# Graph stack of attention and GAT on one core: one head in four is split to float16 and transposed by DMA, GAT logits by Prelu, orders written anew

## Chip, core and metric

The kernel runs on one core of one Trainium2 chip. The metric is the device time of one execution in microseconds (us), the median of several. The engines named are TensorE (PE in the profile; PEld are its weight loads), VectorE (DVE), ScalarE (ACT), GpSimd (POOL) and SyncE (SP, which issues every DMA of this kernel).

## What is computed

The input x is 16 batches of 512 nodes by 256 features, adj a 512 x 512 matrix of zeros and ones. Four layers follow one another, each added to its input and put through a layer norm:

```python
x = layernorm(x + L0(x, adj))   # multi-head attention: 8 heads of 32, masked by adj, softmax, times v, output projection
x = layernorm(x + L1(x, adj))   # deg * (x Wi^T + b) + adj (x Wj^T)
x = layernorm(x + L2(x, adj))   # GAT: logits = leaky(e_src[i] + e_dst[j], slope 0.2), masked, softmax, times x W
x = layernorm(x + L3(x, adj))   # as L1
```

Attention takes scores = q k^T / sqrt(32), minus infinity where adj is 0, and attn = softmax(scores) times v, per head. GAT takes Wh = x W, e_src = Wh a_src, e_dst = Wh a_dst and out = softmax(masked leaky logits) Wh.

## The kernel before

A batch has four tiles (NT) of 128 nodes and two halves (NC) of 128 features. Attention is cut into 32 **units** a batch: one head, one tile of 128 queries, all 512 keys. `unit(u)` gives tile t, head place g (0 to 3) within the half c. Eight units make a **group** (four heads, two tiles), four groups a batch. A unit goes this way:

- `scores` (L1086, PE): one float16 matmul of 512 columns, high and low halves of q and k stacked in 96 rows, into `s_ps`
- `row_max` (L845, DVE): mask added, `z` written, the row's maximum kept as `nmax`
- `exp_scores` (L665, ACT): `p` = exp(nmax - z) in float32, with the row's sum
- `transpose_p` (L1093, PE): four float32 transposes of 128 x 128 into `pt_ps`
- `evict_pt` (L676, ACT): `pt_ps` copied to `pT`, which has two sets of a group's size
- `times_v` (L1108, PE): once a group is there, in two **parts** of two key tiles k each. For each k and each of the four heads a float32 product of v (128 x 32) with pT (128 x 256) goes into the 32 rows of `o_ps` that are the head's; the four heads lie in four column strips of the array. The profile records two matmuls for each float32 product.

`p` and `z` are rings of four units (RING). Other products (q, k, v, the output, the layers' own) are float16 products of high and low halves, three for each pair (`split_pairs`), in three side banks of PSUM (L1117). Halves are made by ACT (high: a copy to float16; `qk_high`, `x_high`, `e_high` L738) and by POOL (low: the difference; `split_qk`, `split_x`, `e_low` L606). Inputs of L1 to L3 and the GAT's e are turned by DMA transposes from SP (`turn_x` L514, `turn_e` L522, each 128 x 1024 float16); `pack` (L507) issues 24 DMAs a batch that lay q and k out for the scores.

GAT: `neighbour_max` (L936, DVE) masks e_dst into `zm`; `logits` (L962, L965, DVE) makes 0.2 (zm + s) in `zs` and then the greater of that and zm + s; `exp_gat` (L732, ACT) follows, then `e_high`, `e_low`, `turn_e`, and `gat_out` on PE. A layer norm is `bn_stats` (L888), `bn_aggr`, a power on POOL (`rsqrt`) and `ln_apply` (L900, DVE).

Every engine works its own list in order. Three tables (WHEN for the middle batches, FIRST for two, LAST for three) give each step of each batch a slot; a batch has 2048 slots, the steps of a batch spread over nearly five times that, so that about five batches are in work at once. A slot is a place in the engine's order, not a time: times come from the semaphore waits in the steps. The two sets of pT let a group's products run while the next is filled, and `scores` of unit u waits for `row_max` of u-2, since `s_ps` has two banks.

Of the kernel before, what the change touches and what calls it, by code (L numbers as in the profile page):

```python
# [9 lines left out]
ALU = mybir.AluOpType  # L10
# [12 lines left out]
LAYERS = (0, 1, 2, 3)  # L23

# [4 lines left out]
    "sync": {"load_xt": [239], "pack": [2279, 2722], "load_xr": [4349], "store": [9753], "turn_x1": [5346, 5509],  # L29
             "turn_x2": [6490, 6528], "turn_e": [7045, 7079, 7233, 7234], "turn_x3": [7730, 7863]},  # L30
    "gpsimd": {"scale_xt": [611], "split_xt": [716], "split_qk": [1505, 1778, 2332, 2720], "shift_xr": [4548],
               "split_x1": [5649], "add_bias1": [6059], "split_x2": [6497], "split_x3": [8323], "add_bias3": [8524],
               "e_low": [7329, 7383, 7476, 7502], "rsqrt": [5412, 6477, 8295, 9433]},
# [8 lines left out]
    "vector": {"row_max": [2017, 2081, 2145, 2209, 2273, 2337, 2405, 2465, 2529, 2593, 2657, 2721, 2785, 2849, 2913,
               2977, 3041, 3105, 3169, 3237, 3301, 3361, 3425, 3490, 3554, 3617, 3681, 3745, 3809, 3873, 3937, 4001],
               "evict_qk": [849, 1005, 1062, 2015], "sum_inverse": [3100, 4148], "normalise": [3829, 4558], "o_low":
               [3893, 4582], "add_y0": [4693, 4758], "mean_var0": [4797], "apply0": [5012, 5099], "ax_low1": [5329,
               5370], "add_mi1": [5476, 5479], "add_mj1": [5537, 5601], "mean_var1": [5603], "apply1": [5703, 5746],
               "neighbour_max": [6312, 6330, 6346, 6393], "columns": [6166], "logit_max": [6446], "logits": [6533,
               6665, 6718, 6861], "wh_low": [6615, 6892], "add_yo": [7160, 7346], "mean_var2": [7352], "apply2":
               [7517, 7520], "ax_low3": [7874, 7940], "add_mi3": [8031, 8069], "add_mj3": [8068, 8116], "mean_var3":
               [8186], "apply3": [9061, 9373]},  # L50
    "tensor": {"scores": [2017, 2081, 2145, 2209, 2273, 2337, 2401, 2465, 2529, 2593, 2657, 2721, 2785, 2849, 2913,
               2977, 3045, 3105, 3169, 3233, 3297, 3361, 3425, 3489, 3553, 3617, 3681, 3745, 3809, 3873, 3937, 4001],
               "transpose_p": [2332, 2396, 2460, 2524, 2588, 2652, 2716, 2780, 2844, 2908, 2972, 3036, 3100, 3164,
# [8 lines left out]
        "sync": {"load_xt": [53], "pack": [3522, 3885], "load_xr": [631], "store": [9425], "turn_x1": [5928, 5990],  # L62
                 "turn_x2": [6426, 6475], "turn_e": [7409, 7634, 7729, 7787], "turn_x3": [8082, 8368]},
        "gpsimd": {"scale_xt": [28], "split_xt": [236], "split_qk": [1390, 1448, 1975, 2663], "shift_xr": [4621],
                   "split_x1": [5401], "add_bias1": [5455], "split_x2": [6622], "split_x3": [7902], "add_bias3":
                   [8166], "e_low": [6867, 7266, 7331, 7401], "rsqrt": [5218, 5930, 7864, 9407]},
        "scalar": {"exp_scores": [339, 387, 539, 614, 1103, 1263, 1286, 1440, 1508, 1916, 2199, 2459, 2563, 2584,
                   2721, 2752, 2853, 2870, 2922, 2955, 2976, 3092, 3105, 3171, 3234, 3344, 3406, 3407, 3442, 3637,
                   3666, 3762], "evict_pt": [591, 1214, 1227, 1503, 1705, 1892, 2184, 2187, 2295, 2533, 2554, 2645,
                   2677, 2815, 2919, 2969, 3009, 3022, 3112, 3127, 3201, 3270, 3306, 3403, 3536, 3545, 3639, 3656,  # L70
                   3695, 3785, 3821, 3978], "xt_high": [1], "qk_high": [189, 209, 210, 1648], "v_evict": [249, 2579],
                   "r_evict": [3550, 4117], "o_high": [3882, 4390], "x_high1": [4883], "ax_high1": [5073, 5112],
                   "x_high2": [5770], "exp_gat": [6571, 6687, 6832, 6892], "e_high": [6646, 6711, 6879, 6900],
                   "wh_high": [6465, 6751], "x_high3": [7433], "ax_high3": [7560, 7677], "other_weights": [88]},
        "vector": {"row_max": [251, 414, 748, 762, 805, 809, 872, 908, 911, 997, 1006, 1153, 1299, 1444, 1722, 1829,
                   2292, 2532, 2534, 2672, 2709, 2840, 2944, 3221, 3252, 3349, 3350, 3607, 3758, 3816, 3888, 3989],
                   "evict_qk": [56, 64, 65, 834], "sum_inverse": [3581, 4092], "normalise": [3932, 4498], "o_low":
                   [4189, 4657], "add_y0": [4844, 4900], "mean_var0": [4927], "apply0": [4998, 5017], "ax_low1":
                   [5171, 5463], "add_mi1": [5584, 5596], "add_mj1": [5623, 5675], "mean_var1": [5729], "apply1":
# [168 lines left out]
def build(nc, x, xT, adj, adjT, wts, w_gat, a_src, a_dst, b_col_in, b_out, b_layer, out):  # L248
# [10 lines left out]
    SCORE = 1.0 / DH ** 0.5 / (XS * XS)  # L259
    HALF = N // 2  # L260
    RING = 4
    assert UNITS % RING == 0

    with ExitStack() as ctx:
        def sb(name, shape, dt):
# [1044 lines left out]
```

## Time and profile before

| | |
|---|---|
| median of 3 runs (lowest, highest) | 1186.94 us (1186.91, 1189.65) |
| the profiled execution | 1186.98 us, of which the span is 1184.9 us |
| busy: PE / DVE / ACT / POOL | 1106.2 / 1052.3 / 915.2 / 525.2 us (93 / 89 / 77 / 44% of the span) |
| DMA queue of SP | 39% of 16 engines' time |

Read it from the engines' shares to the stretches: the span has a filling, a steady and an emptying part, and the profile gives the busy time of each stretch, the waits in it and the order of instructions. A matmul's end is modelled, so what one costs is read from start to start. Instructions of ACT overlap by some 0.1 us, so the same holds there.

### The profile page before, as it was taken

The numbers are of one execution on the slowest core, as the hardware profiler recorded it, in microseconds if no ns is written. First come the engines' busy times: TensorE is split into PE (matmuls) and PEld (weight loads), VectorE is DVE, ScalarE is ACT, GpSimd is POOL, SyncE is SP. The second block draws the span as 40 slices with busy tenths as digits, with TensorE's granted clock in tenths as the row PEclk, the third lists the DMA queues.
The fourth block names the chain that finished last, engine by engine and source line by source line (L and its number), as shares of the span: only waits on it lengthen the run. The fifth ranks groups of instructions, "written<-read, shape, count | busy, mean of one in ns | idle before, by whom it ended". The sixth has DMA issues, their size and how long they took to land. (4 is left out here: it accounts for less than half of the span.)

```text
span 1184.9 us, 29145 instructions
## 1 busy us (share of the span) xinstructions
PE 1106.2 (93%) x9536; PEld 789.0 (67%) x9536; DVE 1052.3 (89%) x2751; ACT 915.2 (77%) x2051; POOL 525.2 (44%) x407
## 2 busy tenths in 40 slices
PE   3899999999999999999999999999999999999754
PEld 1466676766777677677777777677777766776542
DVE  3887999999999898999999899999989999999773
ACT  3898978869888887978888797888879787878220
POOL 3214454553536354454626445453635345352522
PEclk8999999999999999999999999999999999999977
DMA  8114334443434444353434445243434424252431
GB/s 261 30 44 90 68 64 92 92 99 55 91 81 89 92 89 98 64 115 66 81 91 81 99 68 129 47 103 77 98 74 98 100 46 103 42 107 37 90 58 49
DMA packets 225716, 99.56 MB, mean 84 GB/s; under 512 B 176288, under 2 KB 220448, under 8 KB 225568
## 3 DMA queue, kind: packets, MB, share of 16 engines
q1 hardware_dynamic: 225568, 97.70, 39.0%
q8 instruction: 79, 1.29, 0.5%
q14 instruction: 69, 0.57, 0.2%
HBM read 22.15 MB, written 8.39 MB: 26 GB/s over the span
## 5 line engine op out<-in xcount | busy, mean ns | idle before, releaser
L665 ACT ACTIVATE p<-z,nmax 128x512 f32<-128x512 f32 x512 | 368.5, 721 | 33.4 <-DVE nmax L845 26.0
L845 DVE CUSTOM_DVE_ANT_0 z<-s_ps,mask 128x512 f32<-128x512 f32 x512 | 346.4, 683 | 36.8 <-issue 26.8
L676 ACT ACTIVATE pT<-pt_ps 128x512 f32<-128x512 f32 x512 | 300.0, 592 | 94.8 <-PE pt_ps L1093 90.7
L1093 PE MATMUL pt_ps<-ident,p 128*128 128x128 f32 x2048 | 309.2, 275 | 4.1 <-ACT pT L676 3.8
L1093 PEld LDWEIGHTS pt_ps<-ident,p 128*128 128x128 f32 x2048 | 240.2, 141 | 76.5 <-issue 32.5
L1086 PE MATMUL s_ps<-qkp 96*128 96x512 f16 x512 | 193.5, 384 | 15.0 <-DVE nmax L845 10.3
L601 POOL TENSOR_TENSOR x_split<-res,x_split 128x1024 f16<-128x1024 f32 x48 | 102.7, 2140 | 151.7 <-ACT x_split L713 151.7
L588 POOL TENSOR_TENSOR qk<-qk 128x512 f16<-128x512 f32 x64 | 76.4, 1194 | 174.4 <-ACT qk L689 174.1
L900 DVE TENSOR_SCALAR res<-res,mv,rstd 128x256 f32<-128x256 f32 x256 | 135.4, 580 | 15.9 <-POOL rstd L619 15.9
L1108 PE MATMUL o_ps<-pT,v 128*32 128x256 f32 x2048 | 136.0, 385 | 0.2 <-ACT pT L676 0.2
L1117 PE MATMUL side_ps<-aT,x_split 128*128 128x512 f16 x512 | 122.2, 383 | 9.8 <-POOL x_split L601 9.4
L606 POOL TENSOR_TENSOR e_split<-e,e_split 128x512 f16<-128x512 f32 x64 | 79.0, 1238 | 69.5 <-ACT e_split L738 68.7
L1117 PE MATMUL side_ps<-wh,eT 128*128 128x256 f16 x768 | 92.0, 278 | 14.2 <-issue 10.2
L665 ACT ACTIVATION_READ_ACCUMULATOR p<-z,nmax 128x1 f32 x512 | 101.4, 198 | 0.0
L888 DVE BATCH_NORM_STATS2 stats<-res 128x6 f32<-128x256 f32 x256 | 96.4, 418 | 4.4
L1117 PEld LDWEIGHTS side_ps<-wh,eT 128*128 128x128 f16 x768 | 76.3, 100 | 28.8 <-issue 14.2
L1117 PEld LDWEIGHTS side_ps<-aT,x_split 128*128 128x128 f16 x512 | 49.9, 98 | 65.5 <-issue 14.2
L1108 PEld LDWEIGHTS o_ps<-pT,v 128*32 128x32 f32 x2048 | 53.9, 109 | 54.7 <-issue 27.2
L1117 PE MATMUL side_ps<-w_hi,ax 128*128 128x256 f16 x512 | 87.0, 272 | 2.1 <-DVE ax L905 2.0
L570 POOL TENSOR_TENSOR xt_l<-xt,xt_h 128x1024 f16<-128x1024 f32 x16 | 35.4, 2215 | 103.3 <-ACT xt_h L682 103.3
L713 ACT ACTIVATE x_split<-res 128x1024 f16<-128x1024 f32 x48 | 50.8, 1057 | 39.4 <-DVE res L900 39.0
L596 POOL TENSOR_TENSOR res<-res,deg_b 128x1024 f32<-128x1024 f32 x32 | 76.4, 2387 | 0.4
(108 smaller groups left out, 2149.8 us busy)
## 6 DMA issues: line engine op xcount, KB each, us to landing
qkp<-qk SPq DMA_DIRECT2D x384, 64.0 KB, 2.0
xt<-xT SPq DMA_DIRECT2D x16, 512.0 KB, 4.0
xr<-x SPq DMA_DIRECT2D x16, 512.0 KB, 5.0
out<-res SPq DMA_DIRECT2D x16, 512.0 KB, 2.9
zm<-adj SPq DMA_DIRECT2D x1, 1024.0 KB, 8.5
eT<-adjT SPq DMA_DIRECT2D x1, 1024.0 KB, 10.7
eT<-e_split SPq DMA_TRANSPOSE x64, 3.2
x1T<-x_split SPq DMA_TRANSPOSE x32, 3.4
```

What stands on the lines that cost most here:

```text
L588: pool.tensor_tensor(qk16[:, c, LOW[w], :], qk[:, n % 2, :], qk16[:, c, HIGH[w], :], ALU.subtract).then_inc(qk_lo, 1)
L601: pool.tensor_tensor(x_split[L][:, 1], res[L][:], x_split[L][:, 0], ALU.subtract).then_inc(x_lo[L], 1)
L606: pool.tensor_tensor(e_split[:, t % 2, 1, :], e[:, t % 2, :], e_split[:, t % 2, 0, :], ALU.subtract).then_inc(e_lo, 1)
L665: act.activation(p[:, u % RING, :], z[:, u % RING, :], ACT.Exp, bias=nmax[:, u:u + 1], scale=-1.0, accum_out=sum_p[:, sum_column(u):sum_co ...
L676: act.activation(pT[:, grp % 2, g, :, P * (t % 2):P * (t % 2) + P], pt_ps[u % 2][:].rearrange("p (k q) -> p k q", k=NT), ACT.Copy).then_in ...
L845: dve.tensor_tensor_reduce(z[:, u % RING, :], s_ps[u % 2][:], mask[:, t, :], -SCORE, -FAR, ALU.add, ALU.min, nmax[:, u:u + 1]).then_inc(z_ ...
L888: dve.bn_stats(stats[:, L, t, :], src[:, t, :]).then_inc(st_ready[L], 1)
L900: dve.tensor_scalar(dst[:, t, :], src[:, t, :], mv[:, L, t, 0:1], rstd[:, L, t:t + 1], ALU.subtract, ALU.mult).then_inc(ln_ready[L], 1)
L1086: pe.matmul(s_ps[u % 2][:], qkp[:, 0, h, P * t:P * t + P], qkp[:, 1, h, :], start=True, stop=True).then_inc(s_done, 1)
L1093: mm = pe.transpose(pt_ps[u % 2][:, P * k:P * k + P], p[:, u % RING, P * k:P * k + P], ident[:])
L1108: mm = pe.matmul(o_ps[DH * g:DH * g + DH, HALF * th:HALF * th + HALF], v[:, k, DH * h:DH * h + DH], pT[:, grp % 2, g, k, :], start=(k == 0 ...
L1117: mm = pe.matmul(dst, lhs, rhs, start=(n == 0), stop=(n == len(pairs) - 1))
```

## The change

Of each group, the two units of head place 3 (TURNED) are no longer transposed by PE. ACT copies their p to float16 (`p_high`), POOL subtracts (`p_low`), and SP transposes both halves with one DMA (`turn_p`, 128 x 1024) straight into pT's place, read as float16. `times_v` takes for that head three float16 products for each k (high high, low high, high low) from halves of v, made by `v_high` and `v_low`. So that the low half keeps its digits, exp's bias gets ln 1024 for these units (`shift_max`, one small ACT instruction for two units), which their sum takes out again; v's scale changes with it in `v_evict` and `r_evict`. `evict_pt` and `transpose_p` run over 24 units a batch and not 32. The ring of p grows from four to eight units. `logits` on DVE goes; `leaky` on ACT does it with one Prelu per tile, in place, with s as the bias, and waits no more for `logit_max`. All tables are written anew. The core of the diff:

```diff
-    RING = 4
+    RING, P_RING = 4, 8
+    TURNS, PLAINS = UNITS // 4 * len(TURNED), UNITS // 4 * (4 - len(TURNED))
+        p_split = sb("p_split", [P, PER_T, 2, N], F16)
+        v_split = sb("v_split", [P, 2, NT, NC, TW], F16)
-        zs = sb("zs", [P, 2, N], F32)
 # SP
+            def turn_p(b, i):
+                grp, r = divmod(i, PER_T)
+                g, t = TURNED[r // 2], r % 2
+                sp.wait_ge(p_hi, count(TURNS, b, i + 1))
+                sp.wait_ge(p_lo, count(TURNS, b, i + 1))
+                sp.wait_ge(pv_done, count(4, b, grp - 1))
...
+                sp.dma_start_transpose(pT16[:, grp % 2, g, :, :, P * t:P * t + P].rearrange("p w k q -> p (w k) q"),
+                                       p_split[:, r].rearrange("p w n -> p (w n)")).then_inc(p_turned[r], 16)
 # POOL
+            def p_low(b, i):
...
+                pool.wait_ge(p_hi, count(TURNS, b, i + 1))
+                pool.wait_ge(p_turned[r], count(16 * 4, b, 16 * (i // PER_T)))
+                pool.tensor_tensor(p_split[:, r, 1, :], p[:, u % P_RING, :], p_split[:, r, 0, :],
+                                   ALU.subtract).then_inc(p_lo, 1)
+            def v_low(b):
...
+                pool.tensor_tensor(v_split[:, 1], v[:].rearrange("p t (c o) -> p t c o", c=NC)[:, :, :, P - TW:P],
+                                   v_split[:, 0], ALU.subtract).then_inc(v_lo, 1)
 # ACT
+            def shift_max(b, i):
...
+                act.activation(nmax_t[:, 2 * i:2 * i + 2], nmax[:, u:u + 2], ACT.Identity, bias=log_es[:, 0:1],
+                               scale=1.0).then_inc(max_shifted, 1)
             def exp_scores(b, u):
-                act.wait_ge(pt_done, count(UNITS, b, u - RING + 1))
+                act.wait_ge(*p_free(b, u))
...
+                if unit(u)[1] in TURNED:
+                    i = kind_index(u)
+                    act.wait_ge(max_shifted, count(TURNS // 2, b, i // 2 + 1))
+                    bias = nmax_t[:, i:i + 1]
+            def p_high(b, i):
...
+                act.wait_ge(p_turned[r], count(16 * 4, b, 16 * (i // PER_T)))
+                act.activation(p_split[:, r, 0, :], p[:, u % P_RING, :], ACT.Copy).then_inc(p_hi, 1)
+            def leaky(b, t):
+                act.wait_ge(scol_ready, count(1, b + 1))
+                act.wait_ge(zm_ready, count(NT, b, t + 1))
+                act.activation(zm[:, t, :], zm[:, t, :], ACT.Prelu, bias=scol[:, t, 0:1], scale=1.0,
+                               alpha=SLOPE).then_inc(lz_ready, 1)
 # DVE
-            def logits(b, t):
-                dve.wait_ge(nm2_ready, count(1, b + 1))
-                dve.wait_ge(lz_ready, count(NT, b, t - 1))
-                dve.tensor_scalar(zs[:, t % 2, :], zm[:, t, :], scol[:, t, 0:1], SLOPE,
-                                  ALU.add, ALU.mult).then_inc(zs_ready, 1)
-                dve.wait_ge(zs_ready, count(NT, b, t + 1))
-                dve.scalar_tensor_tensor(zm[:, t, :], zm[:, t, :], scol[:, t, 0:1], zs[:, t % 2, :],
-                                         ALU.add, ALU.max).then_inc(lz_ready, 1)
 # PE, times_v
-                    pe.wait_ge(pt_ready, count(UNITS, b, GROUP * (grp + 1)))
+                    pe.wait_ge(pt_ready, count(PLAINS, b, PER_P * (grp + 1)))
+                    for r in range(PER_T):
+                        pe.wait_ge(p_turned[r], count(16 * 4, b, 16 * (grp + 1)))
+                    pe.wait_ge(v_lo, count(1, b + 1))
                 for k in (2 * part, 2 * part + 1):
-                    for g in range(4):
+                    for g in PLAIN:
                         h = 4 * c + g
-                        mm = pe.matmul(o_ps[DH * g:DH * g + DH, HALF * th:HALF * th + HALF],
-                                       v[:, k, DH * h:DH * h + DH], pT[:, grp % 2, g, k, :],
+                        mm = pe.matmul(out(g), v[:, k, DH * h:DH * h + DH], pT[:, grp % 2, g, k, :],
                                        start=(k == 0), stop=(k == NT - 1))
+                    for n, (wv, wp) in enumerate(((0, 0), (1, 0), (0, 1))):
+                        for g in TURNED:
+                            o = DH * (g - TURNED[0])
+                            mm = pe.matmul(out(g), v_split[:, wv, k, c, o:o + DH], pT16[:, grp % 2, g, wp, k, :],
+                                           start=(k == 0 and n == 0), stop=(k == NT - 1 and n == 2))
```

The tables differ throughout. In WHEN, for one: times_v from [2911, 3019, 3759, 3833, 4180, 4407, 4459, 4559] to [2895, 2896, 3838, 3856, 4225, 4340, 4508, 4558], store from [9753] to [9394].

## Rows read from the trace of the kernel before

**Rows 1.** The page's first part: busy us, share of the span, instructions.

```profile
PE 1106.2 (93%) x9536; PEld 789.0 (67%) x9536; DVE 1052.3 (89%) x2751; ACT 915.2 (77%) x2051; POOL 525.2 (44%) x407
```

**Rows 2.** Busy us by stretch: PE, PEld, DVE, ACT, POOL; clock, DMA share, GB/s.

```profile
590.00:1050.00 460.00, 452.70 (x3987) 327.24 (x3985) 428.28 (x1132) 380.33 (x858) 216.10 (x167) 1.00 0.40 86
```

**Rows 3.** The same for the first and the last stretch.

```profile
0.00:60.00 60.00, 35.71 (x200) 20.00 (x201) 38.22 (x68) 36.24 (x74) 17.08 (x19) 0.91 0.48 145
1068.00:1185.00 117.00, 79.17 (x637) 55.82 (x635) 80.32 (x212) 40.80 (x82) 39.65 (x34) 0.88 0.31 58
```

**Rows 4.** The stores: ns min/median/max, first and last start in us.

```profile
L527 SPq DMA_DIRECT2D out<-res x16: 380/398/582, 224.6 to 1181.6; - x16
```

**Rows 5.** Waits of PE, 590 to 1050 us: total, times, longest.

```profile
PE s_ps L1086 <- DVE nmax L845: 4.2, 9, 1.5
```

**Rows 6.** Timeline of PE, 602 to 606 us: start us, us, instruction.

```profile
602.40 0.27 PE L1117 MATMUL side_ps<-w_lo,ax 128*128 128x256 f16 x1
602.51 0.38 PE L1117 MATMUL side_ps<-w_hi,ax 128*128 128x256 f16 x2
...
604.79 0.60 PE L1093 MATMUL pt_ps<-ident,p 128*128 128x128 f32 x4
605.22 0.38 PE L1086 MATMUL s_ps<-qkp 96*128 96x512 f16 x1
```

**Rows 7.** Timeline of PE around one part of times_v.

```profile
606.68 0.16 PE L1117 MATMUL side_ps<-wab_l,x2T 128*128 128x2 f16 x1
606.78 1.07 PE L1108 MATMUL o_ps<-pT,v 128*32 128x256 f32 x16
607.78 0.66 PE L1093 MATMUL pt_ps<-ident,p 128*128 128x128 f32 x4
```

**Rows 8.** The chain that ended last: two parts behind one another.

```profile
1066.00 1.86 PE o_ps L1108 x32
```

**Rows 9.** L1108 alone in one window of 0.22 us, columns as rows 2.

```profile
606.99:607.21 0.22, 0.22 (x8) 0.13 (x4) 1.00 0.00 0
```

**Rows 10.** Timeline of ACT, 701 to 704 us.

```profile
701.53 0.61 ACT L738 ACTIVATE e_split<-e 128x512 f16<-128x512 f32 x1
702.05 0.57 ACT L676 ACTIVATE pT<-pt_ps 128x512 f32<-128x512 f32 x1
702.53 0.71 ACT L665 ACTIVATE p<-z,nmax 128x512 f32<-128x512 f32 x1
703.14 0.19 ACT L665 ACTIVATION_READ_ACCUMULATOR p<-z,nmax 128x1 f32 x1
```

**Rows 11.** Groups of instructions: count, busy us, mean ns, idle before.

```profile
L606 POOL TENSOR_TENSOR e_split<-e,e_split 128x512 f16<-128x512 f32 x64 | 79.0, 1238 | 69.5 <-ACT e_split L738 68.7
...
L965 DVE SCALAR_TENSOR_TENSOR zm<-zm,scol,zs 128x512 f32<-128x512 f32 x64 | 65.8, 1028 | 2.3
...
L962 DVE TENSOR_SCALAR zs<-zm,scol 128x512 f32<-128x512 f32 x64 | 33.5, 523 | 0.0
...
L654 ACT ACT_TABLE_LOAD x1 | 1.3, 1283 | 0.7 <-PEq L1285 0.7
```

**Rows 12.** Line L900: ns min/median/max, first and last start.

```profile
L900 DVE TENSOR_SCALAR res<-res,mv,rstd x256: 399/408/2527, 94.6 to 1181.2; 128x256 f32<-128x256 f32 x128
```

**Rows 13.** Timeline of the tail, logits and what stands around them.

```profile
1140.73 3.15 DVE L900 TENSOR_SCALAR res<-res,mv,rstd 128x256 f32<-128x256 f32 x4
...
1141.22 2.52 POOL L606 TENSOR_TENSOR e_split<-e,e_split 128x512 f16<-128x512 f32 x2 [5.09 <-ACT e_split L738]
...
1145.70 0.72 ACT L732 ACTIVATE e<-zm,nm 128x512 f32<-128x512 f32 x1 [3.19 <-DVE zm L965]
```

**Rows 14.** SP: packs and turned e, issue ns min/median/max, time to landing.

```profile
L507 SPq DMA_DIRECT2D qkp<-qk x384: 585/597/2152, 19.5 to 1046.1; - x192
...
L522 SPq DMA_TRANSPOSE eT<-e_split x64: 1231/1252/2667, 146.3 to 1150.9; - x64
...
DMA to landing us min/median/max: 3.0/3.2/5.2
```

More of the change, by code:

```diff
@@ L23 @@
 LAYERS = (0, 1, 2, 3)
+TURNED = (3,)
 UNIT = range(0, SLOTS, 64)
 WHEN = {
[L29 to L33, printed above, removed]
@@ L42 @@
[L42 to L50, printed above, removed]
@@ L61 @@
     {
[L62 to L66, printed above, removed]
@@ new lines @@
+        "sync": {"load_xt": [239], "pack": [1847, 3037], "load_xr": [4175], "store": [9353], "turn_x1": [5464, 5485],
+                 "turn_x2": [6184, 6193], "turn_e": [6897, 6927, 6965, 7210], "turn_x3": [8064, 8261], "turn_p":
+                 [3282, 3291, 3431, 3716, 4063, 4130, 4484, 4690]},
+        "gpsimd": {"scale_xt": [626], "split_xt": [1802], "split_qk": [1889, 2245, 2249, 2252], "shift_xr": [4634],
+                   "split_x1": [5299], "add_bias1": [5488], "split_x2": [6447], "split_x3": [8152], "add_bias3":
+                   [8369], "e_low": [7037, 7149, 7406, 7468], "rsqrt": [5165, 6058, 7838, 9008], "p_low": [3223,
+                   3348, 3394, 3636, 4067, 4275, 4493, 4589], "v_low": [3288]},
@@ new lines @@
+        "sync": {"load_xt": [221], "pack": [1627, 2577], "load_xr": [2973], "store": [9881], "turn_x1": [5464, 5800],
+                 "turn_x2": [6299, 6520], "turn_e": [6815, 6823, 6910, 7193], "turn_x3": [7642, 7863], "turn_p":
+                 [2903, 3073, 3650, 3881, 4164, 4232, 4453, 4573]},
+        "gpsimd": {"scale_xt": [637], "split_xt": [983], "split_qk": [1463, 1660, 2604, 2621], "shift_xr": [4481],
+                   "split_x1": [5555], "add_bias1": [5637], "split_x2": [6427], "split_x3": [8367], "add_bias3":
+                   [8395], "e_low": [6714, 6918, 7275, 7651], "rsqrt": [5238, 6069, 7915, 8925], "p_low": [2952,
+                   3112, 3637, 3717, 4052, 4193, 4429, 4476], "v_low": [3385]},
@@ L260, in build @@
     HALF = N // 2
-    RING = 4
-    assert UNITS % RING == 0
+    RING, P_RING = 4, 8
+    TURNS, PLAINS = UNITS // 4 * len(TURNED), UNITS // 4 * (4 - len(TURNED))
+    PER_T, PER_P = 2 * len(TURNED), 2 * (4 - len(TURNED))
+    PLAIN = [g for g in range(4) if g not in TURNED]
+    TW = DH * len(TURNED)
+    assert UNITS % RING == UNITS % P_RING == 0 and list(TURNED) == list(range(TURNED[0], 4))
     with ExitStack() as ctx:
@@ L533, in step @@
                         load_xt(b)
+                    for i, b in due(j, slot, at, "turn_p"):
+                        turn_p(b, i)
                     for c, b in due(j, slot, at, "pack"):
@@ L627, in step @@
                         split_qk(b, n)
+                    for i, b in due(j, slot, at, "p_low"):
+                        p_low(b, i)
+                    for _, b in due(j, slot, at, "v_low"):
+                        v_low(b)
                     for t, b in due(j, slot, at, "e_low"):
@@ L750, in step @@
                         ax_high(b, 3, c)
+                    for t, b in due(j, slot, at, "leaky"):
+                        leaky(b, t)
                     for t, b in due(j, slot, at, "exp_gat"):
@@ L1035, in step @@
                         logit_max(b)
-                    for t, b in due(j, slot, at, "logits"):
-                        logits(b, t)
                     for c, b in due(j, slot, at, "ax_low1"):
```

382 lines of the change are left out of this document (226 added, 156 removed), and 57 rows, old and new, of tables (FIRST, LAST, WHEN).

## The prediction

> **What bounds the kernel now.** I read the page's first part first: TensorE (PE) is busy 1106.2 us, 93% of the span of 1184.9 [rows 1]. A share is a mean over a filling, a steady and an emptying stretch, so next I read the busy time by stretch. From 590 to 1050 us PE is busy 452.70 us of 460, or 98.4%, at a granted clock of 1.00; VectorE (DVE) 93.1%, ScalarE (ACT) 82.7%, GpSimd (POOL) 47.0% [rows 2]. The first 60 us and the last 117 are different: PE idles 24.3 and 37.8 us there [rows 3]. The stores give the period: 15 intervals between 224.6 and 1181.6 us, 63.8 us a batch [rows 4], which is 62.8 us of PE work at 98.4%. Of the 7.3 us in which PE idles in those 460, 4.2 are waits for row_max [rows 5]. So in the middle the kernel is as long as PE's work; at the ends it is as long as chains.
>
> **What PE loses.** Unit transposes: four matmuls start at 604.79 and the scores behind them at 605.22, so one unit costs 0.43 to 0.44 us, taken as 0.435 [rows 6]. The change takes 8 of 32 units a batch from PE: 8 x 0.435 = 3.48 us, 55.7 us in 16 batches. Their weights are loaded under the matmul before, so no more than this comes back.
> Parts of times_v: a part (two k, four heads) starts at 606.78, and the next work at 607.78, 1.00 us [rows 7]. Two parts side by side take 1.86, not 2.00, and a part starts about 0.08 us late behind other work (606.68 to 606.78, where neighbours are 0.02 to 0.05 apart) [rows 7, 8]. Entering and leaving this four-column form thus costs about 0.22 us. By the order tables PE enters it 123 times now and 111 times after: 12 x 0.22 = 2.6 us less.
>
> **What PE gains: the open price.** For each k the turned head now takes three float16 products of 256 columns in place of one float32 product. A float16 matmul of 256 columns starts 0.109 us after the last (602.40 to 602.51) [rows 6]; three are 0.33 us. A part has 16 recorded matmuls, two for each float32 product. They start in fours, 0.215 us apart: each window of 0.22 us holds four that began in it and four of the last [rows 9]. So a k costs 0.43 us now, in which every head's column strip is used. After the change three strips still have 0.43 us of float32, and the fourth 0.33 us of float16. If strips run on their own, a k stays at 0.43: price 0. If only the mean number in flight counts, it is (6 x 0.215 + 3 x 0.109)/4 = 0.40: a gain of 0.4 us a batch. If the three products, all in one strip, stand in the way of what follows, it is 6 x 0.215/4 + 0.33 = 0.65: +0.22 a k, 16 k a batch, 3.5 us a batch. I take 0, since the starts in fours show that two passes of each of four heads fit in 0.43 us with little waste, and keep both ends.
> On this the pages disagree. The Trainium skill, "TensorEngine Tiling (Array Packing)", Key Properties, says that different tiles load and multiply in parallel, which is the 0.43. The Trainium skill, "TensorE: Matmul & The Clock Gate", Part 3, says that matmuls start and end strictly in program order, which gives the 0.65; the kernel before has no three products in one strip to decide it.
>
> **ACT.** Behind one another, an eviction takes 0.48 us (702.05 to 702.53), a copy to float16 0.52 (701.53 to 702.05), and an exp 0.61 until its accumulator read starts (702.53 to 703.14), which shows 0.19 [rows 10]. Removed: 8 x 0.48 = 3.8 us a batch. Added: p_high, 8 x 0.52 = 4.2; leaky, four instructions with a bias by row as the exp, 4 x 0.61 = 2.4; shift_max, four of two columns, between 0 and a whole exp, taken as the 0.19 of the read, 0.8; v_high, half a copy, 0.3. Sum +3.9 a batch on 52.8 (82.7% of 63.8): 56.7. p_high also waits for the transfer of the group before (16 us old, so long landed), and behind it on ACT stand exps and evictions.
>
> **DVE and POOL.** The logits go: 523 + 1028 ns [rows 11], four times, 6.2 us a batch, from 59.4 to 53.2. POOL gets p_low, 8 x 1.24 as e_low [rows 11] = 9.9, and v_low 0.6: from 30.0 to 40.5 us a batch. That has a price on DVE: apply (L900) is 408 ns at the median, but up to 2527 [rows 12], and in the tail four of them take 3.15 us beside two e_low that start 0.5 us later [rows 13]. Say a tenth of them, 26, lose 1.5 us each, 40 us in the run: a third more POOL brings some 0.8 us a batch. The Trainium skill, "SBUF - State Buffer", "SBUF: two separate sides", says the same as an exclusive lock of DVE and GpSimd; the trace agrees (2527 against 408 ns). With it DVE ends at 54.0.
>
> **SP and the DMA queue.** turn_p adds 8 issues of 1.25 us, 10.0 us a batch, to 24 packs of 0.60 (14.4), 10 transposes (12.5) and three plain DMAs (1.5) [rows 14, 4]: 38.4 us of a period. Behind a turn_p that waits for p_low stand the packs of the next batch (for its scores), load_xr, turn_x and turn_e. Transfers are busy 0.40 of the time [rows 2]; were all of that the 10 transposes, 18 would make 0.72. So neither is full. Landing takes 3.2 us [rows 14]. A turned pair goes exp, p_high 0.6, p_low 1.2, transposed 3.2 to 4.5: 5 to 6 us where transposing and evicting take 1.1. Groups are 16 us apart, and PE has scores, plain units and side work queued meanwhile; without that cover each group would lose 4 us. times_v waits for these transfers, and what stands behind it on PE are the scores, and so all of softmax.
>
> **The sum.** Span = PE busy + PE idle. Busy: 1106.2 - 55.7 - 2.6 = 1047.9. Idle: 78.7 now. Of the saved work about 1.5 batches' worth, 5.2 us, lies in the two end stretches, where PE waits anyway and gets idle instead. The period would be 60.3 us, with ACT at 94%, DVE 90%, POOL 67%: ACT was at 83%. With less room PE's idle share in the middle, 1.6%, should rise; I take 2.5%, +9 us. At the ends: the last group ends 4 to 5 us later by the longer path, the first perhaps too where nothing covers it; GAT's chain gains about 1, since an exp waited 3.19 us for logits that stood behind L900 [rows 13], but ACT now does both: +4. Span 1047.9 + 78.7 + 5.2 + 9 + 4 = 1144.8. The profiled execution took 1186.98 for a span of 1184.9, 2.1 more, and stands at the median (1186.94): 1146.9, say **1147 us**.
>
> **The rivals.**
> 1. *The three products hold up half of what they could* (0.54 a k): +1.75 us x 14.5 batches = 25: 1172. For: they share one strip. Against: the even fours.
> 2. *Slower: they queue wholly, program order* (0.65 a k): 3.5 x 14.5 = 51: 1198. It decides from the point where a k costs 0.60 us (0.17 more, 40 us in 14.5 batches of 16 k).
> 3. *Slower by far: each change between float32 and float16 in a part empties the array*, at the 0.14 of leaving a part [rows 8], 32 times a batch: 4.5 + 3.5 - on 1147, x 14.5: 1263. Against: transposes in float32 and scores in float16 follow one another with no gap (605.22 is 0.43 behind 604.79) [rows 6].
> 4. *ACT and the in-order queues take over*: ACT's 56.7 us leave 3.6 of slack in a period of 60.3; if waits cost PE 5.3% and not 2.5%, +1.7 a batch: 1172. The waits on ACT pT and DMA pT would show it.
> 5. *Prelu needs its own table*: a load is 1.28 us [rows 11]; up to 8 a batch are 10.3 on ACT's 56.7, a period of 67.0 or more: 1187 + 14.5 x 3.2 = 1233. The Trainium skill, "ScalarE: Activation LUTs", "Table sets: the hidden batching unit", says that relu-like functions are in every set, which speaks against it; no row here shows Prelu.
> 6. *The saved work was not the limit* (the change does not do what it says): PE shorter, period the same, about 1187. Against: PE at 98.4%.
>
> **How the numbers follow.** Forecast 0.55; rivals: half held up 0.12, queued 0.10, array emptied 0.04, ACT and queues 0.14, table 0.03, nothing 0.02. The forecast's own range is 1125 (no more idle than now, -16; mean in flight, -6) to 1165. For 8 in 10 both rivals at 1172 must be in, with their spread: 1125 to 1190; what is above is the full queue and the emptied array. Under 0.3% (3.6 us, about what a measurement tells from no change) lie the last rival and part of the full queue: same 0.05; slower 0.16; faster 0.79.
>
> **What would show each step.** PE's transposes x1536, not 2048; times_v x2304 (18 a part), with a part at 1.00 us start to next start (1.44 if queued); PE about 97.5% in the middle; stores 60 to 61 us apart; ACT about 93%; L900's mean above 580; one table load. I am wrong if a part is longer than 1.2 us, if PE is under 96% in the middle, or if the end stretch grows by over 10 us.

## The result, and the profile after

The changed kernel takes 1174.6 us (median of four runs, 1171.1 to 1177.0), the kernel before 1186.9 in the same comparison: a ratio of 0.989, 95% interval [0.987, 0.991]. It is 1.1% faster, where 3.4% (1147 us) was forecast. The profiled execution took 1177.0 us, with a span of 1175.2. The page's first part, which answers to [rows 1]:

```profile
PE 1064.2 (91%) x9280; PEld 758.5 (65%) x9280; DVE 1041.7 (89%) x2623; ACT 968.9 (82%) x2195; POOL 675.7 (57%) x552
```

PE lost 42 us of work, and the span only 10. To see where the rest stayed, take a **period**: the time from one batch's first scores to the next batch's, read from the timeline of PE. Busy time in two periods of the kernel before, columns as [rows 2]:

```profile
605.20:673.40 68.20, 67.92 (x598) 49.16 (x597) 63.83 (x171) 56.83 (x128) 32.29 (x26) 1.00 0.43 86
673.40:741.60 68.20, 67.93 (x599) 49.16 (x598) 63.78 (x171) 56.83 (x128) 33.74 (x26) 1.00 0.43 86
```

The same two batches of the changed kernel:

```profile
604.00:672.40 68.40, 65.09 (x582) 46.92 (x581) 65.29 (x163) 60.16 (x138) 42.22 (x35) 1.00 0.58 117
672.40:740.80 68.40, 65.09 (x583) 46.93 (x582) 65.60 (x163) 60.17 (x138) 42.24 (x35) 1.00 0.55 117
```

The reader is to see three things. The period did not shrink: 68.2 us before, 68.4 after. PE is busy 2.8 us less in it and stands idle for 3.3. (It really waits longer: a matmul's recorded end lies beyond the next one's start, so a short wait hides under it. From a unit's last transpose to the scores behind it PE takes 0.23 us on average here; with nothing to wait for it takes 0.11, as in a5 below.) And DVE, which lost the logits, is busier than before: 65.3 to 65.6 us instead of 63.8. The whole gain of the run lies outside these periods: counted from 0, batch 11 begins at 741.6 and 740.8 us, batch 15 at 1015.1 and 1008.1, and the span ends at 1184.9 and 1175.2. What PE waits for in the two periods of the changed kernel (total, times, longest) is always DVE:

```profile
PE s_ps L1197 <- DVE nmax L968: 2.9, 6, 0.8
PE side_ps L1237 <- DVE ax L1028: 2.4, 4, 0.7
PE side_ps L1237 <- DVE res L1005: 1.0, 2, 0.5
```

Which DVE instructions became longer shows in the groups of the kernel before (count, busy us, mean ns, idle before):

```profile
L900 DVE TENSOR_SCALAR res<-res,mv,rstd 128x256 f32<-128x256 f32 x256 | 135.4, 580 | 15.9 <-POOL rstd L619 15.9
L873 DVE SCALAR_TENSOR_TENSOR o_l<-o,b_col,o_h 128x512 f16<-128x512 f32 x32 | 27.1, 846 | 4.3 <-ACT o_h L707 3.6
L861 DVE COPY rinv<-rsum 128x512 f32<-128x512 f32 x32 | 16.7, 521 | 1.1
```

and of the changed one:

```profile
L1023 DVE TENSOR_SCALAR res<-res,mv,rstd 128x256 f32<-128x256 f32 x256 | 199.9, 828 | 10.4 <-POOL rstd L694 10.3
L996 DVE SCALAR_TENSOR_TENSOR o_l<-o,b_col,o_h 128x512 f16<-128x512 f32 x32 | 41.5, 1296 | 1.5 <-ACT o_h L815 1.5
L984 DVE COPY rinv<-rsum 128x512 f32<-128x512 f32 x32 | 32.6, 1019 | 1.1
...
L668 POOL TENSOR_TENSOR p_split<-p,p_split 128x512 f16<-128x512 f32 x128 | 151.3, 1191 | 136.1 <-ACT p_split L778 134.2
```

The same instructions, in the same number, take 64.5 + 14.4 + 15.9 = 94.8 us more. Summed over the three steady periods from 535.7 to 740.8 us it is 5.75 + 1.67 + 1.46 = 8.9 us a batch, while the logits took 6.7 us a batch away. All three read and write SBUF alone; row_max, which reads PSUM, kept its 0.68 us. Not every instruction on SBUF stretches, though: `bn_stats`, which reads one SBUF tensor, stayed at 418 ns, and the 114 of them that lie wholly within a POOL instruction take 431 ns at the most.

```profile
L1011 DVE BATCH_NORM_STATS2 stats<-res 128x6 f32<-128x256 f32 x256 | 96.4, 418 | 4.4
```

Beside what does an apply stretch? POOL's timeline in one batch:

```profile
650.05 1.01 POOL L694 TENSOR_TENSOR rstd<-ve,half_neg 128x4 f32<-128x4 f32 x1
651.03 2.38 POOL L655 TENSOR_TENSOR res<-res,deg_b 128x1024 f32<-128x1024 f32 x1
...
663.61 1.16 POOL L668 TENSOR_TENSOR p_split<-p,p_split 128x512 f16<-128x512 f32 x1
664.73 2.42 POOL L655 TENSOR_TENSOR res<-res,deg_b 128x1024 f32<-128x1024 f32 x1
```

and DVE's:

```profile
651.43 3.09 DVE L1023 TENSOR_SCALAR res<-res,mv,rstd 128x256 f32<-128x256 f32 x4
...
663.67 3.63 DVE L1023 TENSOR_SCALAR res<-res,mv,rstd 128x256 f32<-128x256 f32 x2 [0.20 <-POOL rstd L694]
```

An apply takes 0.40 us undisturbed. POOL's `rsqrt` releases the four applies of a layer norm and, in the new order, goes straight on to `add_bias` (2.4 us), or to a `p_low` and then to `add_bias` (at 663.61). In the first case one apply takes 2.1 us, until `add_bias` ends, and the other three 0.40 each; in the second, one takes 1.2 us beside `p_low` and the next 2.5 beside `add_bias`. I take what each apply lasts beyond 0.40 us and the POOL instruction that runs when it starts. A steady period has 2.2 us of such stretch before and 8.0 after; of the 8.0, 3.8 us fall beside `add_bias`, which stood beside none before, 1.8 beside `split_xt`, 1.6 beside `e_low` and only 0.8 beside the new `p_low`. Counted the same way, `o_low` stretches beside `split_x`, and the copy of rinv beside `split_qk` and `p_low` (0.8 us a batch). So some 1.7 us a batch stand beside `p_low`; the rest stands beside POOL work that the kernel before has too, where it met fewer of these instructions. Most of the 8.9 us comes from which instructions now meet, and not from the added work itself.

The Trainium skill, "SBUF — State Buffer", "SBUF: two separate sides", describes a pair of ports shared by DVE and GpSimd as an exclusive lock: of a GpSimd instruction and a DVE instruction that is in a two-port mode, or has two SBUF inputs while the GpSimd one reads SBUF, whichever starts first holds the pair for its whole instruction, and the other is blocked. The trace agrees for the apply: 2.1 us beside 2.38 us of GpSimd.

A part of `times_v` costs what was priced. In PE's timeline:

```profile
610.36 0.38 PE L1237 MATMUL side_ps<-xt_l,w_hi 128*128 128x512 f16 x1
610.67 0.42 PE L1224 MATMUL o_ps<-pT,v 128*32 128x256 f32 x3
610.69 0.39 PE L1229 MATMUL o_ps<-pT,v_split 128*32 128x256 f16 x2
610.91 0.39 PE L1224 MATMUL o_ps<-pT,v 128*32 128x256 f32 x2
...
611.34 0.39 PE L1224 MATMUL o_ps<-pT,v 128*32 128x256 f32 x3
611.66 0.39 PE L1197 MATMUL s_ps<-qkp 96*128 96x512 f16 x1
```

It begins at 610.67 and the next work at 611.66: 0.99 us, against 1.00 in [rows 7]. The float32 passes start in threes, about 0.22 us apart, and the six float16 products of the fourth strip start among them, 0.11 us apart.

### The profile page after: what moved, and what is told of

Read it like the earlier page. It is cut to its first block and busy times, and to the rows that moved or that the text cites. A ratio compares the mean times of both kernels' runs of the same rounds, so it can differ in the third digit from the quotient of the medians.

```text
span 1175.2 us, 29378 instructions
## 1 busy us (share of the span) xinstructions
PE 1064.2 (91%) x9280; PEld 758.5 (65%) x9280; DVE 1041.7 (89%) x2623; ACT 968.9 (82%) x2195; POOL 675.7 (57%) x552
## 5 line engine op out<-in xcount | busy, mean ns | idle before, releaser
L758 ACT ACTIVATE p<-z,nmax 128x512 f32<-128x512 f32 x384 | 276.3, 721 | 6.0 <-DVE nmax L968 5.8
L769 ACT ACTIVATE pT<-pt_ps 128x512 f32<-128x512 f32 x384 | 225.4, 590 | 42.9 <-PE pt_ps L1205 27.3
L1205 PE MATMUL pt_ps<-ident,p 128*128 128x128 f32 x1536 | 234.6, 277 | 2.3 <-ACT pT L769 2.2
L668 POOL TENSOR_TENSOR p_split<-p,p_split 128x512 f16<-128x512 f32 x128 | 151.3, 1191 | 136.1 <-ACT p_split L778 134.2
L1197 PE MATMUL s_ps<-qkp 96*128 96x512 f16 x512 | 189.6, 388 | 39.1 <-DVE nmax L968 33.6
L1205 PEld LDWEIGHTS pt_ps<-ident,p 128*128 128x128 f32 x1536 | 185.9, 142 | 46.7 <-issue 17.3
L1023 DVE TENSOR_SCALAR res<-res,mv,rstd 128x256 f32<-128x256 f32 x256 | 199.9, 828 | 10.4 <-POOL rstd L694 10.3
L1197 PEld LDWEIGHTS s_ps<-qkp 96*128 96x128 f16 x512 | 49.9, 98 | 90.6 <-DVE nmax L968 42.4
L1229 PE MATMUL o_ps<-pT,v_split 128*32 128x256 f16 x768 | 104.5, 276 | 0.0
L758 ACT ACTIVATE p<-z,nmax_t 128x512 f32<-128x512 f32 x128 | 91.5, 715 | 2.1 <-issue 0.6
```

What stands on the lines that cost most here:

```text
L668: pool.tensor_tensor(p_split[:, r, 1, :], p[:, u % P_RING, :], p_split[:, r, 0, :], ALU.subtract).then_inc(p_lo, 1)
L758: act.activation(p[:, u % P_RING, :], z[:, u % RING, :], ACT.Exp, bias=bias, scale=-1.0, accum_out=sum_p[:, sum_column(u):sum_column(u) + ...
L769: act.activation(pT[:, grp % 2, g, :, P * t:P * t + P], pt_ps[i % 2][:].rearrange("p (k q) -> p k q", k=NT), ACT.Copy).then_inc(pt_ready, 1)
L1023: dve.tensor_scalar(dst[:, t, :], src[:, t, :], mv[:, L, t, 0:1], rstd[:, L, t:t + 1], ALU.subtract, ALU.mult).then_inc(ln_ready[L], 1)
L1197: pe.matmul(s_ps[u % 2][:], qkp[:, 0, h, P * t:P * t + P], qkp[:, 1, h, :], start=True, stop=True).then_inc(s_done, 1)
L1205: mm = pe.transpose(pt_ps[i % 2][:, P * k:P * k + P], p[:, u % P_RING, P * k:P * k + P], ident[:])
```

## The experiments

**Theory 1**: DVE has taken PE's place. Its SBUF-only instructions wait out POOL's long ones, and this holds the period at 68.4. **Theory 2**: something else holds it (the new order, queues), and DVE's longer instructions lie in slack. **Theory 3**: DMA holds it, by the turned P's transfers. Periods below are means of five, from batch 7 to batch 12; what is put down to one batch is taken in the window from 535.70 to 740.80 us where nothing else is said. The ratios are to the kernel before, which took 1186.1 to 1190.0 us in the comparisons of these runs. After a profile's windows row (535.70 to 740.80 us, columns as before) stands its group of applies. The windows rows of the kernel before and of the changed one:

```profile
535.70:740.80 205.10, 204.28 (x1792) 147.69 (x1791) 191.87 (x512) 170.48 (x384) 99.38 (x76) 1.00 0.42 86
535.70:740.80 205.10, 195.18 (x1743) 140.70 (x1741) 196.40 (x487) 180.41 (x412) 126.61 (x103) 1.00 0.57 117
```

**a1: the subtraction of P's lower half cut to two columns.**

```diff
-                pool.tensor_tensor(p_split[:, r, 1, :], p[:, u % P_RING, :], p_split[:, r, 0, :],
+                pool.tensor_tensor(p_split[:, r, 1, 0:2], p[:, u % P_RING, 0:2], p_split[:, r, 0, 0:2],
```

> The changed kernel, with p_low subtracting 2 columns and not 512 (the low half of the turned p is left out of the result; it is zeros). Every wait, transfer and matmul stays. Theory 1 (the new POOL work takes the port that DVE's SBUF-to-SBUF instructions need; DVE, at 65.5 us of a period of 68.4, sets the pace through row_max): POOL loses 9 us a batch, the apply line's mean falls from 828 ns to 600 or less, DVE to 58 us a batch, PE's work of some 64.5 us becomes the bound, the period falls to 65 to 65.7 and the time to 1128 to 1142 us. Theory 2 (orders, ACT at 88% and the longer way over the DMA queue set the pace): the way gets only 1.1 us shorter, time 1168 to 1176.

```profile
535.70:740.80 205.10, 198.33 (x1787) 143.92 (x1779) 192.24 (x497) 184.30 (x422) 103.88 (x105) 1.00 0.60 119
L1024 DVE TENSOR_SCALAR res<-res,mv,rstd 128x256 f32<-128x256 f32 x256 | 185.7, 773 | 10.0 <-POOL rstd L695 10.0
```

Measured 1149.3 us, ratio 0.966 [0.964, 0.968], period 67.0. The direction is theory 1's, the size is not: the time lies between the two ranges, and I had expected applies back under 600 ns and they stand at 773. `add_bias` still stretches them by 4.0 us a batch. So `p_low` is not the main partner of the applies' collision; most of what DVE gets back comes from the other two groups (o_low 1296 to 1091 ns, the copy 1019 to 702; over five periods 1.7 us a batch, against 0.6 from the applies).

**a2: p_low's work nearly doubled**, by a second subtraction of 384 columns whose result nobody reads.

```diff
+                pool.wait_ge(p_lo, count(TURNS, b, i))
+                pool.tensor_tensor(again[:], p[:, u % P_RING, 0:384], p_split[:, r, 0, 0:384], ALU.subtract)
```

> The changed kernel, with a second subtraction of 384 columns ahead of each p_low on POOL, into a buffer nobody reads: some 0.9 us of POOL more, 8 times a batch. Theory 1: DVE's SBUF-to-SBUF instructions wait more often, 3 to 6 us a batch; period 71 to 75, time 1215 to 1280. Theory 2: POOL has 26 us a batch to spare and the way of a turned pair is 0.9 us longer, 1172 to 1185.

Measured 1200.1 us, ratio 1.008 [1.006, 1.010], period 70.3: between the two expectations. DVE's wait for `rsqrt` in the changed kernel, then DVE's and PE's waits in a2, all from 535.7 to 740.8 us:

```profile
DVE res L1023 <- POOL rstd L694: 0.6, 3, 0.2
...
DVE res L1026 <- POOL rstd L697: 6.8, 4, 2.2
...
PE s_ps L1200 <- DVE nmax L971: 9.3, 6, 2.9
```

The applies did not get longer (801 ns). What grew is DVE's wait for `rsqrt`, from 0.6 us to 6.8: POOL's queue is in order, and `rsqrt` stands behind the added work. POOL reaches DVE in two ways, by stretching its instructions and by releasing them late, and theory 1 had only the first.

**a5 and b5: the apply in a form that its neighbour does not stretch**, in the changed kernel and in the one before: with an accumulator it runs as another instruction. That form alters the applied value, so the layer norms compute something else; the instructions and their order are the same but for 16 reads of the accumulator a batch.

```diff
-                                      ALU.subtract, ALU.mult).then_inc(ln_ready[L], 1)
+                                      ALU.subtract, ALU.mult, spare[:, L, t:t + 1]).then_inc(ln_ready[L], 1)
```

> The changed kernel, with the layer norm's apply in the form that also writes an accumulator, so that it should run on one read port (16 instructions a batch; the accumulated value is used by nobody). Theory 1: an apply costs about what bn_stats of the same shape and an accumulator read cost, 0.42 + 0.08 us, and no more stretches beside POOL: mean 828 to about 530 ns, DVE 4 to 6 us a batch less, period 65 to 66, time 1130 to 1150. Theory 2: DVE is shorter, but the time stays at 1168 to 1178. If this form holds the port too: each instruction 0.08 longer, 1175 to 1200.

```profile
535.70:740.80 205.10, 201.28 (x1828) 147.62 (x1827) 181.53 (x561) 188.81 (x436) 130.39 (x108) 1.00 0.62 121
L1024 DVE TENSOR_SCALAR_CACHE_REDUCE res<-res,mv,rstd 128x256 f32<-128x256 f32 x256 | 125.6, 536 | 9.8 <-POOL rstd L695 9.1
```

The same run from batch 7 to batch 12, five periods:

```profile
446.31:770.61 324.30, 320.38 (x2903) 235.19 (x2901) 289.18 (x890) 299.65 (x686) 208.33 (x171) 1.00 0.62 122
```

Measured 1124.3 us, ratio 0.946 [0.943, 0.949], period 64.9, PE busy 98.1%: below the expected 1130. `p_low`, `add_bias` and the order are untouched, and POOL has nearly as much to do (208.33 / 5 = 41.7 us a batch against 42.2); only the apply no longer waits for it, and DVE's work falls from 65.5 to 57.8 us a batch.

> The kernel before with the same form of apply. There PE is busy 99.6% of a period of 68.35 us and DVE 93.6%, so both theories expect no gain: 1180 to 1190. An apply goes from 580 to about 530 ns and never over 600 if the form frees it of POOL.

```profile
535.70:740.80 205.10, 204.27 (x1795) 147.93 (x1794) 191.94 (x560) 170.57 (x384) 98.22 (x75) 1.00 0.43 88
L901 DVE TENSOR_SCALAR_CACHE_REDUCE res<-res,mv,rstd 128x256 f32<-128x256 f32 x256 | 125.0, 535 | 15.8 <-POOL rstd L620 15.8
```

Measured 1187.3 us, ratio 0.998 [0.997, 0.999]: the same edit is worth 50 us in one kernel and 2 in the other. It frees no time here: an instruction of 0.54 us and its accumulator read of 0.08 take the place of a mean of 0.58, and DVE's work stays (191.94 us against 191.87). So b5 shows that the form brings nothing of its own; that DVE does not limit the kernel before is for b8 and b4 to show. Theory 2 falls by a5: orders, transfers and POOL's work stayed, and the period went with DVE's.

**c2: add_bias after the applies.** In batches 3 to 11 POOL holds each bias until the other layer norm's applies are done.

```diff
+                if L == 1 and 3 <= b <= 11:
+                    pool.wait_ge(ln_ready[2], count(NT, b))
+                if L == 3 and 3 <= b <= 11:
+                    pool.wait_ge(ln_ready[1], count(NT, b + 2))
```

> The changed kernel, with two waits more on POOL in batches 3 to 11: add_bias of layer 1 waits for the applies that follow the rsqrt of layer 2 ahead of it, add_bias of layer 3 for those of layer 1. Nothing else. Theory 1, sharpened (the new order puts POOL's 2.4 us add_bias where DVE's applies are released, so one apply in four waits for all of it: 3.8 us a batch): DVE loses up to 3.7 us in 9 batches, the period there goes from 68.4 to 65.5-66.5, time 1142 to 1160. Theory 1 as first put (p_low is what holds DVE up): within 4 us of 1175. Theory 2 (orders, ACT, queues): POOL's list only gets later, 1172 to 1185.

```profile
535.70:740.80 205.10, 198.46 (x1796) 143.11 (x1794) 187.83 (x498) 182.89 (x418) 127.28 (x103) 1.00 0.60 120
L1027 DVE TENSOR_SCALAR res<-res,mv,rstd 128x256 f32<-128x256 f32 x256 | 165.6, 695 | 10.6 <-POOL rstd L698 10.6
```

Measured 1161.6 us, ratio 0.979 [0.977, 0.981], period 67.0: 1.6 us above the sharpened range. The stretch beside `add_bias` is gone (8.0 to 4.2 us a batch), DVE's work fell by 4.1 us a batch (65.5 to 187.83 / 205.10 x 67.0 = 61.4), but the period by 1.4 only, since the held bias makes DVE wait 2.5 us a batch for it (total, times, longest in three periods):

```profile
DVE res L1040 <- POOL res L659: 7.5, 6, 1.5
```

**c1: POOL's whole-residual instructions in quarters**, and **c3: c1 with c2**. The edit for `add_bias`; `split_x` and `split_xt` likewise:

```diff
-                pool.tensor_tensor(res[L][:], res[L][:], deg_b[L][:], ALU.add).then_inc(bias_added[L], 1)
+                for t in range(NT):
+                    last = pool.tensor_tensor(res[L][:, t], res[L][:, t], deg_b[L][:, t], ALU.add)
+                last.then_inc(bias_added[L], 1)
```

> The changed kernel, with GpSimd's whole-residual operations (the degree's bias, the lower halves of x and of the residual) each issued as four of a quarter of the columns; the output is the same. In the changed kernel these take 2.1 to 2.4 us, and an apply of VectorE (0.40 us alone) that starts beside one takes up to 2.46 us: 3.78 us a batch beside the bias and 1.8 beside the residual's lower half. Theory 1 (VectorE paces the changed kernel, and its apply waits until GpSimd's running operation ends): in quarters of about 0.6 us an apply waits 0.6 at the most and then gets in between two quarters, so 5.6 us a batch become 1.4 to 2.2; VectorE's 65.5 us of a 68.4 us period fall to about 62, PE's 65.1 and its waits then set 66 to 67, and the median falls by 16 x 1.4 to 16 x 2.4 us from 1175: 1136 to 1153. The move of the bias behind the applies gave 1161.6 for 3.8 us of stretch, so the upper half of that range is likelier. Theory 2 (the stretch is not set by the length of GpSimd's operation; the next quarter keeps VectorE out as the rest of the whole did): applies as long as before, a mean of about 830 ns, 1170 to 1180. Theory 3 (VectorE is not the limit): applies shorter and the time 1170 to 1180 all the same.

```profile
535.70:740.80 205.10, 200.58 (x1807) 147.56 (x1805) 186.82 (x507) 187.72 (x431) 142.18 (x166) 1.00 0.62 120
L1031 DVE TENSOR_SCALAR res<-res,mv,rstd 128x256 f32<-128x256 f32 x256 | 159.1, 670 | 14.1 <-POOL rstd L702 14.1
```

Measured 1140.1 us, ratio 0.960 [0.959, 0.962], period 65.6, PE 97.8%, with the same output. An apply now slips in after each quarter. DVE's timeline, then POOL's:

```profile
562.66 2.95 DVE L1031 TENSOR_SCALAR res<-res,mv,rstd 128x256 f32<-128x256 f32 x4 [0.34 <-POOL rstd L702]
...
562.52 2.94 POOL L660 TENSOR_TENSOR res<-res,deg_b 128x256 f32<-128x256 f32 x4
```

Four applies and four quarters take turns over 2.95 us, 0.74 a pair. The sum of a blocked layer norm hardly changes (3.09 us whole), but the worst apply from 535.7 to 740.8 us is 1.25 us and not 2.46, and the whole stretch falls from 8.0 to 4.6 us a batch. Theory 1's range held it; by theories 2 and 3 of this expectation nothing should have moved. (The 1.8 us that it puts beside the residual's lower half stand beside `split_xt`, which the edit cuts as well.)

> The changed kernel with both remedies: GpSimd's whole-residual operations in quarters, and the two bias additions of the batches 3 to 11 held until the other layer norm's four applies are done; same output. Theory 1: the stretch that is left is that beside the lower halves of P and of e (2.4 us a batch); but holding the bias costs waits of VectorE for the added bias (2.5 us a batch in the run with that move alone), which quarters do not take away, so it gains over the quarters alone only if a quarter still stretches an apply noticeably: 1135 to 1155, within 8 us of the quarters alone. Theory 2 (quarters do nothing): as the move alone, 1158 to 1165.

Measured 1140.8 us, ratio 0.961 [0.959, 0.963]; applies 569 ns, period 65.6. Shorter applies, same time: PE is busy 97.9% (200.80 of 205.10), so there is little left to free, and DVE waits 2.8 us a batch for the held bias.

**b8: the quarters in the kernel before.** The same edit as c1, as a control.

> The kernel before, with GpSimd's whole-residual operations in quarters, the same edit that took the changed kernel from 1175 to 1140.1 us; same output. Theory 1 (the edit frees VectorE, which paces the changed kernel alone; here PE is busy 99.6% of a period of 68.2 us, and 2.2 us a batch of applies are stretched): no gain to be had, 0.9% either way at the most: 1180 to 1192. Theory 2 (the edit speeds the kernel whatever paces it, by GpSimd's rsqrt or its lower halves coming sooner): it gains here too what it gained there: 1150 to 1165.

```profile
535.70:740.80 205.10, 203.76 (x1799) 147.32 (x1795) 188.47 (x510) 169.86 (x385) 104.83 (x130) 1.00 0.41 86
```

Measured 1180.9 us, ratio 0.995 [0.994, 0.997], period 68.1. DVE's work falls by about 1 us a batch and the period by 0.1. The edit gains 5 us there and 34 in the changed kernel, as theory 1 has it.

**a3: the logits back on DVE**, in place, behind `logit_max`; Prelu gone.

```diff
-                act.activation(zm[:, t, :], zm[:, t, :], ACT.Prelu, bias=scol[:, t, 0:1], scale=1.0,
-                               alpha=SLOPE).then_inc(lz_ready, 1)
+                dve.tensor_scalar(zm[:, t, :], zm[:, t, :], scol[:, t, 0:1], 1.0,
+                                  ALU.add, ALU.mult).then_inc(zs_ready, 1)
+                dve.wait_ge(zs_ready, count(NT, b, t + 1))
+                dve.scalar_tensor_tensor(zm[:, t, :], zm[:, t, :], SLOPE, zm[:, t, :],
+                                         ALU.mult, ALU.max).then_inc(lz_ready, 1)
```

> The changed kernel with the GAT's logits back on DVE: two instructions a tile, in place, of the shapes of before (adding the column, then the greater of it and its fifth), right behind logit_max, and no Prelu on ACT. Theory 1 (DVE sets the pace): DVE gets 5.5 to 7 us a batch, period 72 to 75, time 1225 to 1280. Theory 2 (ACT sets the pace): ACT loses 2.4 us a batch, 1150 to 1175.

```profile
535.70:740.80 205.10, 186.93 (x1611) 132.97 (x1610) 198.81 (x478) 161.80 (x371) 119.37 (x97) 0.97 0.55 110
```

Measured 1248.0 us, ratio 1.052 [1.050, 1.053], period 73.5, DVE busy 96.9%. DVE got 5.7 us a batch more (198.81 / 205.10 x 73.5 = 71.2 against 65.5) and the period grew by 5.1: as a pace setter's should.

**b4 and b7: Prelu alone, in the kernel before.** b4 puts `leaky` right ahead of `exp_gat`; b7 some rows of the schedule earlier.

```diff
-             'leaky': [6509, 6630, 6718, 6856]
+             'leaky': [6455, 6560, 6700, 6825]
```

> The kernel before with only the logits moved to ACT as one Prelu a tile, in its own orders (each at the place of the logits or of exp_gat, whichever is first). PE's work stays and PE is busy 99.6% of a period: both theories expect 1178 to 1188, DVE 6 us a batch shorter, ACT 2.4 longer; one table load in the run. If Prelu needed its own table: over 1220.

```profile
535.70:740.80 205.10, 201.15 (x1756) 145.35 (x1749) 171.90 (x480) 174.38 (x391) 95.87 (x75) 1.00 0.39 85
```

Measured 1203.6 us, ratio 1.014 [1.012, 1.016], period 69.4: slower, which neither theory expected. DVE has 5.6 us a batch less (63.8 to 58.2) and that is worth nothing, since PE sets the pace; ACT has more, and PE now waits for evictions, which it did not from 605.2 to 741.6 us of the kernel before. Its waits in that stretch here:

```profile
PE pt_ps L1421 <- ACT pT L1007: 2.1, 4, 0.8
PE side_ps L1445 <- DVE qk L1193: 0.5, 2, 0.3
```

> The kernel before with the leaky logits on ScalarE, as in the run that took 1203.6 us against 1186.2, but each of the four Prelu instructions of the batches 3 to 11 is issued a few rows of the schedule before its exponential and not right ahead of it. In that run PE waited 1.05 us a batch more for ScalarE's evictions of the transposed P, and its period was 69.4 us against 68.2. Theory A (the place: Prelu, exponential and its accumulator's read stand 1.5 us in a row ahead of an eviction that PE needs): the waits go and nine periods lose up to 1.2 us each: 1190 to 1197. Theory B (the work: 2.9 us more a batch on an in-order engine that the evictions share, wherever it stands): 1200 to 1207.

Measured 1200.6 us, ratio 1.011 [1.010, 1.013], period 69.0; PE waits 1.3 us in the same stretch for ACT's evictions, against b4's 2.1. The place is worth 3 us of the 17, so theory B (the work itself, on the engine that feeds PE) is the better one. That no other place on ACT would be free was not tried.

**a8: the turned P's transfers cut to an eighth.**

```diff
-                sp.dma_start_transpose(pT16[:, grp % 2, g, :, :, P * t:P * t + P].rearrange("p w k q -> p (w k) q"),
-                                       p_split[:, r].rearrange("p w n -> p (w n)")).then_inc(p_turned[r], 16)
+                sp.dma_start_transpose(pT16[:, grp % 2, g, 0, 0:1, P * t:P * t + P],
+                                       p_split[:, r, 0, 0:P]).then_inc(p_turned[r], 16)
```

> The changed kernel, with turn_p moving one tile of 128 x 128 float16 and not eight (most of the turned p is left out of the result; the place is zeroed once). All waits and counts stay. It takes away most of the new transfers' load on the DMA engines. Theory 1: the period stays, time 1168 to 1177. Theory 3 (transfers: DMA share 0.57, packs and turns landing later, PE waiting for them): DMA share back to about 0.42 and 1150 to 1165.

```profile
535.70:740.80 205.10, 195.16 (x1742) 140.69 (x1741) 196.35 (x487) 180.39 (x412) 126.61 (x103) 1.00 0.42 90
```

Measured 1178.0 us (1172.8 to 1179.6), ratio 0.992 [0.990, 0.995], period 68.4. The DMA share fell from 0.57 to 0.42 and nothing else moved. Theory 3 falls as far as the load of the transfers goes. Their time to landing was only shortened (3.2 us at the median to 2.3), but in the changed kernel's two periods PE waits for no transposed P.

## Why the prediction was wrong, step by step

- **What bounds the kernel**: right for the kernel before (PE busy 99.6% of a period; b8 takes 1 us a batch off DVE for 5 us in the whole run, and b4 takes 5.6 off it, puts 2.4 on ACT and is slower). The period was misread: 63.8 us, from the stores averaged over the run [rows 4]. The last stores stand closer together; in the middle it is 68.2. Shares were still right, but every amount that I took as a share of 63.8 came out 6% small.
- **What PE loses, and the three products at price 0**: right. With DVE out of the way (a5) the period falls from 68.2 to 64.9 and PE's work in it from 67.9 to 320.38 / 5 = 64.1, 3.8 less where I had 3.6. A part takes 0.99 us, so rivals 1, 2 and 3 are out. The Trainium skill, "TensorEngine Tiling (Array Packing)", Key Properties, whose rule was that reading, is borne out here: the float16 starts fall between the float32 threes. The reading of strict order, 0.65 us a k, is not: two k take 0.99 us.
- **ACT +3.9 us a batch**: 3.3 measured. **POOL +10.5**: 9.2 measured. One table load in the changed kernel, with Prelu in it, so rival 5 is out.
- **DVE, the step that failed**: "a third more POOL brings some 0.8 us a batch. ... With it DVE ends at 54.0." The term measured 8.9 us a batch, eleven times as much. DVE should have ended at 58.4 of a 68.2 period by that step, and ended at 65.4. I counted how much more POOL would work, and not what it would be doing when `rsqrt` releases the applies: only some 1.7 us a batch stand beside the added `p_low`. I had [rows 12, 13] with the 2.5 us applies in hand and the new order tables before me. I also counted the apply alone, and not `o_low` and the copy of rinv (3.1 us a batch).
- **The sum**: the span came out at 1175.2 and not 1144.8. PE's busy time is 1064.2 us where I had 1047.9, and its idle time 111.0 where I had 96.9. The first is not more work, since the same PE program records 1042.9 us in a5; in the steady periods it is short waits that hide under recorded matmuls. With 2.5% idle forecast for PE in the middle, 4.8% is recorded (3.3 of 68.4), past the 96% that I had named as the sign of being wrong. The steady period gives nothing back; the 12 us came from the last batches. The ends' chains did not grow (batch 15's scores to the end: 169.8 us before, 167.1 after).
- **The rivals**: none was it. Rival 4 gives a time near the measured one, 1172, but by PE's waits for ACT's and the DMA's parts of pT, and in the steady periods PE waits for DVE alone. Rival 6 (period unchanged) describes what happened, at a chance of 0.02, but its reason (PE was not the limit) is false. Missing was the one with DVE as the new limit. The measured 1174.6 lies within the wide range, 1125 to 1190, but outside the forecast's own, which ended at 1165. The wide one reached that far for the two rivals at 1172, and neither happened: that it holds the time is luck.
- **SP, DMA**: neither full, as said (0.57 in the steady periods; a8).

What is left open: which part of the new order brought the gain in the last batches, and whether the changed instructions in the old order would have kept `add_bias` off the applies; neither was run. c2 moves `add_bias` alone.

## What to carry to other kernels

When a change takes work from the engine that sets the pace, price the next busiest engine with its contention as carefully as the first, since its gain ends where that one takes over. DVE and GpSimd are not two independent engines for instructions like the apply, the copy and `o_low`, which live in SBUF (`bn_stats` and the apply with an accumulator were left alone): look at which GpSimd instruction starts at the moment that releases DVE, and how long one of it is, before its total. Cutting long GpSimd instructions into pieces costs little (POOL 142.18 / 205.10 x 65.6 = 45.5 us a batch against 42.2) and gave 34 us here. An edit's worth has to be measured in the kernel that it will stand in: Prelu costs 17 us where PE leads, and taking it back costs 73 where DVE leads.

## What the runs showed of the hardware that was not expected

- DVE and GpSimd take turns instruction by instruction: four applies beside four quarters take 2.95 us together (0.40 us for an apply undisturbed).
- The accumulating form of the apply takes 536 ns (509 to 544 over 256 of them in a5) plus an 84 ns read whatever POOL does; the plain form 0.40 us alone and up to 2.46 beside POOL.
- `bn_stats`, with one SBUF tensor to read, keeps its 0.42 us inside a POOL instruction.
- In column-tiled work, three float16 products fit into the time of one float32 product in the neighbouring strips: a part of 18 recorded matmuls takes 0.99 us, one of 16 took 1.00.
